# A step table revised in a two-layer transformer kernel: low halves on VectorE, the queries' bounce in halves, norms a step later, weight chunks dense

## The diff under test

The shared network's low halves (`shared_low`) move from GpSimd to VectorE, ahead of the gating of the next tile. The queries are stored by column blocks, each block's two sequences apart, with a semaphore for each sequence, and loaded a sequence at a time; the next turn's projections come one step earlier. The second norm's transposes come three steps after their output projection instead of two, except for the last of a turn. The first sum of the shared network gets a step of its own in the middle turns, and their logits go to step 47. In the last turn the 16 weight chunks have steps 0 to 15 instead of two steps in three. The drain has one more step.

```diff
     BACK = [SHARED_ITEMS + [("sum", i) for i in range(TP)] + [("logit", 0)] for p in range(TURNS - 1)]
     BACK.append([("logit", 0)] + SHARED_ITEMS + [("sum", i) for i in range(TP)])
     BANKED = len(BACK[0]) - 1
-    END = (TURNS - 1) * NU + 29 + len(BACK[-1])
-    FFN_AT = [(3, 5, 7, 9, 11)] + [(0, 1, 5, 6, 7, 8, 10, 11, 12, 13, 14, 15, 16)] * (TURNS - 1)
-    OUT_AT = [(14, 18, 23, 28)] + [(18, 21, 23, 28)] * (TURNS - 2) + [(17, 19, 21, 27)]
-    NORM_AT = [tuple(n + 2 for n in OUT_AT[p]) for p in range(TURNS - 1)] + [(19, 21, 23, 28)]
-    BACK_AT = [(31, 32, 33, 34, 35, 36, 37, 37, 38, 39, 40, 41)] * (TURNS - 1) + [tuple(29 + n for n in range(len(BACK[-1])))]
+    END = (TURNS - 1) * NU + 30 + len(BACK[-1])
+    FFN_AT = [(3, 5, 7, 9, 11)] + [(1, 2, 5, 6, 7, 8, 10, 11, 12, 13, 14, 15, 16)] * (TURNS - 1)
+    OUT_AT = [(14, 18, 24, 28)] + [(20, 22, 24, 28)] * (TURNS - 2) + [(17, 19, 21, 28)]
+    NORM_AT = [(17, 21, 27, 30)] + [(23, 25, 27, 30)] * (TURNS - 2) + [(19, 22, 23, 29)]
+    BACK_AT = [(31, 32, 33, 34, 35, 36, 37, 38, 39, 40, 41, 47)] * (TURNS - 2) + [(31, 32, 33, 34, 35, 36, 37, 38, 39, 39, 40, 41)] + [tuple(30 + n for n in range(len(BACK[-1])))]
...
                 ln_stats_at[b + 11 + half] = ln_at[b + 14 + half] = (p + 1, half)
-            for n, item in zip((17, 17, 19, 20, 22), (("xT", p + 1, 0), ("xT", p + 1, 1), ("q", p + 1, 0), ("q", p + 1, 1), ("kv", p + 1, 0))):
+            for n, item in zip((16, 16, 18, 19, 21), (("xT", p + 1, 0), ("xT", p + 1, 1), ("q", p + 1, 0), ("q", p + 1, 1), ("kv", p + 1, 0))):
                 early[b + n].append(item)
...
     LAST = NI - 3
-    def chunk_of(n):
-
+    def chunk_of(p, n):
+
+        if p == TURNS - 1:
+            return n if n < CHUNKS else None
         return None if n % 3 == 2 else n // 3 * 2 + n % 3
...
-    q_out = sem("q_out")
+    q_out = [sem(f"q_out{s}") for s in range(2)]
...
         def load_x(p):
             sp.dma_start(x_in[:, p % 2, :, :], dram["x"].rearrange("(u t p) n -> u p t n", t=TP, p=P)[p]).then_inc(x_got, 16)
-        def store_q(p):
-            sp.wait_ge(item_done.sem, item_done.at(0, number["q", p, DC - 1] + 1))
+        def store_q(p, c):
+            sp.wait_ge(item_done.sem, item_done.at(0, number["q", p, c] + 1))
             if p:
                 sp.wait_ge(q3_got[1], 48 * p)
-            for c in range(DC):
+            for s in range(2):
                 for i in range(2):
-                    sp.dma_start(dram["q_scr"][i, c * P:(c + 1) * P, :], qT[i][:, c, :].bitcast(F32)).then_inc(q_out, 16)
-            sp.wait_ge(q_out, 32 * DC * (p + 1))
+                    sp.dma_start(dram["q_scr"][i, c * P:(c + 1) * P, s * SEQ:(s + 1) * SEQ],
+                                 qT[i][:, c, s * SEQ:(s + 1) * SEQ].bitcast(F32)).then_inc(q_out[s], 16)
         def load_q(p, s):
+            sp.wait_ge(q_out[s], 32 * DC * (p + 1))
             if p:
                 sp.wait_ge(s_full.sem, s_full.at(0, (p - 1) * NU + (s + 1) * NU // 2))
             for r, i in enumerate((0, 1, 0)):
...
-        store_q(0)
+        for c in range(DC):
+            store_q(0, c)
         load_q(0, 0)
         load_q(0, 1)
         for g in range(ALL):
             p, n = divmod(g, NU)
             if n == 0 and p:
                 load_q(p, 1)
-            if chunk_of(n) is not None:
-                chunk(p * CHUNKS + chunk_of(n))
+            if chunk_of(p, n) is not None:
+                chunk(p * CHUNKS + chunk_of(p, n))
             if n == 5 and 0 < p < TURNS - 1:
                 sp.wait_ge(x1_ok.sem, x1_ok.at(0, TP * p))
                 load_x(p + 1)
             if n == 8 and p:
                 store_normed(p - 1)
-            if n == 17 and p:
+            if n == (18 if p + 1 < TURNS else 17) and p:
                 store_sum(p - 1)
-            if n == 18 and p:
+            if n in (19, 20) and p + 1 < TURNS:
+                store_q(p + 1, n - 19)
+            if n == 20 and p + 1 < TURNS:
+                load_q(p + 1, 0)
+            if n == 23 and p:
                 store_logits(p - 1)
-            if n == 20 and p + 1 < TURNS:
-                store_q(p + 1)
-                load_q(p + 1, 0)
...
-        def shared_low(p, m):
-            pool.wait_ge(hs_high.sem, hs_high.at(0, len(ST) * p + m + 1))
-            pool.tensor_tensor(sT[1][:, m, :], gated_s[:, m % 2, :], sT[0][:, m, :].bitcast(F32), ALU.subtract).then_inc(hs_low.sem, 1)
-
         def lows(items):
             for kind, p, i in items:
                 if kind == "ffn" and i % 2 == 0 and i:
                     hidden_low(p, i // 2 - 1)
         pool.sem_inc(h_low.sem, 2)
-        pool.sem_inc(hs_low.sem, 2)
...
@@ -536,12 +536,8 @@
                 if kind == "out":
                     inverse_root(stats_of(i), 1)
             lows(early[g])
-            for q, k in back_at.get(g, ()):
-                kind, i = BACK[q][k]
-                if (kind == "ffs" and i % 2 == 0 and i) or kind == "close":
-                    shared_low(q, i // 2 - 1)
-            if p < TURNS and chunk_of(n) is not None and p * CHUNKS + chunk_of(n) >= 2:
-                split(p * CHUNKS + chunk_of(n))
+            if p < TURNS and chunk_of(p, n) is not None and p * CHUNKS + chunk_of(p, n) >= 2:
+                split(p * CHUNKS + chunk_of(p, n))
...
@@ -576,7 +572,8 @@
                 m = i // 2 - 1
                 act.wait_ge(b_done.sem, b_done.at(0, at))
                 if m == 0:
-                    act.wait_ge(q_out, min(p + 1, TURNS) * 32 * DC)
+                    for s in range(2):
+                        act.wait_ge(q_out[s], min(p + 1, TURNS) * 32 * DC)
                 act.activation(sT[0][:, m, :], gated_s[:, m % 2, :], ACT.Copy).then_inc(hs_high.sem, 1)
...
+        dve.sem_inc(hs_low.sem, 2)
...
@@ -709,6 +707,11 @@
             kind, i = BACK[p][n]
             at = back_count(p, n)
+            if (kind == "ffs" and i % 2 == 0 and i) or kind == "close":
+                m = i // 2 - 1
+                dve.wait_ge(hs_high.sem, hs_high.at(0, len(ST) * p + m + 1))
+                dve.tensor_tensor(sT[1][:, m, :], gated_s[:, m % 2, :], sT[0][:, m, :].bitcast(F32), ALU.subtract)\
+                    .then_inc(hs_low.sem, 1)
             if kind == "ffs" and i % 2 == 0:
                 m = i // 2
                 dve.wait_ge(b_act.sem, b_act.at(0, len(ST) * p + m + 1))
...
     FLUSH = {(0, 0): (1,), (0, 1): (2,), (0, 3): (3,), (0, 5): (4,), (1, 0): (5,), (1, 1): (6,), (1, 2): (7,), (1, 3): (8,),
-             (1, 4): (9,), (1, 5): (10,), (2, 0): (11,), (2, 1): (12, 13), (2, 2): (14, 15, 16)}
-    assert layer["steps"] + 17 == layer["flushed"]
+             (1, 4): (9,), (1, 5): (10,), (2, 0): (11, 12), (2, 1): (13, 14), (2, 2): (15, 16, 17)}
+    assert layer["steps"] + 18 == layer["flushed"]
```

## The computation

```
xn = layernorm(x)
x = x + attn0(xn, Wqkv, out_w, causal) + ffn0(xn, wq_gate, wq_up, wq_down)
xn = layernorm(x)
x = x + attn1(xn, codes * scales, biases) + experts(xn, top 2 of 16) + shared(xn, sw1, sw2, sw3)
```

## Where the time went without the edit

| | before |
|---|---|
| median of 3 runs | 1253.6 us |
| profiled execution | 1250.44 us |
| its span | 1248.0 us |
| TensorE matmul busy | 1088.8 us (87%) |
| VectorE busy | 825.5 us (66%) |
| ScalarE busy | 688.1 us (55%) |
| GpSimd busy | 509.5 us (41%) |
| mean granted TensorE clock | 0.963 |

### Profiler output for the unedited kernel

The page is one execution under the profiler, slowest core; times in us unless marked ns, Lnnn a source line. Parts: engine busy times, 40 slices in busy tenths (PEclk is TensorE's granted clock), DMA queues, the critical chain, the costliest instruction groups (busy, mean ns, idle before and its releaser), DMA issues.

```text
span 1248.0 us, 21569 instructions
## 1 busy us (share of the span) xinstructions
PE 1088.8 (87%) x7522; PEld 1000.8 (80%) x7522; DVE 825.5 (66%) x1609; ACT 688.1 (55%) x1918; POOL 509.5 (41%) x578
## 2 busy tenths in 40 slices
PE   0588797887889756899999999999999999999997
PEld 0477686876878655688888999899999999999996
DVE  3557575665667543478877777676776677777775
ACT  1266464555557432355556666666666666655553
POOL 6345354446426430100077343444343443288600
PEclk9979898989999977999999999999999999999999
DMA  6464853574385323566244445444444544233220
GB/s 165 99 145 145 152 174 98 138 157 161 106 172 182 103 87 119 146 174 227 97 165 151 136 120 176 127 148 134 132 138 123 183 129 138 76 112 117 77 102 17
DMA packets 146509, 166.87 MB, mean 134 GB/s; under 512 B 14082, under 2 KB 110627, under 8 KB 146339
## 3 DMA queue, kind: packets, MB, share of 16 engines
q1 hardware_dynamic: 142786, 157.10, 43.7%
q0 software_dynamic: 3616, 8.40, 2.1%
HBM read 116.70 MB, written 48.76 MB: 133 GB/s over the span
## 4 chain that ended last, share of the span: by engine, by line
PE 57%; DVE 15%; issue 9%; POOL 9%; ACT 5%; DMA 2%; SPq 0%; DVEq 0%; POOLq 0%; ACTq 0%
PE ps_m L1639 21%; PE ps_s L1639 8%; PE ps_t L1639 4%; PE ps_b L1639 3%; POOL d_xs L1292 3%; DVE probs_a L1615 2%; PE ps_c L1639 2%; PE ps_t L1755 2%; PE ps_c L1755 2%; PE ps_b L840 2%; PE ps_t L899 2%; ACT probs_a L1404 2%; PE ps_m L840 2%; PE ps_m L972 1%; DVE neg_max_a L1607 1%
## 5 line engine op out<-in xcount | busy, mean ns | idle before, releaser
L1639 PE MATMUL ps_m<-xTa,w_qk 128*128 128x512 f32 x768 | 201.7, 402 | 12.5 <-DMA xTa<-d_xn1T 9.7
L1404 ACT ACTIVATE probs_a<-ps_s,neg_max_a 128x256 f32<-128x256 f32 x256 | 118.0, 473 | 142.6 <-DVE neg_max_a L1607 142.6
L1639 PEld LDWEIGHTS ps_m<-xTa,w_qk 128*128 128x128 f32 x768 | 139.0, 191 | 42.8 <-DMA xTa<-d_xn1T 9.9
L554 ACT ACTIVATE probs<-ps_s,neg_max 128x128 f32<-128x128 f32 (+1 forms) x256 | 104.8, 421 | 50.6 <-DVE neg_max L785 49.1
L1305 POOL CAST we_down<-raw_down_e 88x512 fp32r<-88x512 f32 x48 | 29.2, 609 | 229.7 <-DMA raw_down_e<-in_we_down 229.7
L1607 DVE TENSOR_REDUCE neg_max_a<-ps_s 128x2 f32<-128x512 f32 x128 | 88.1, 691 | 51.8 <-PE ps_s L1639 50.1
L562 ACT ACTIVATE pT<-ps_t 128x512 fp32r<-128x512 f32 x96 | 57.5, 599 | 116.8 <-PE ps_t L899 116.4
L1639 PE MATMUL ps_m<-w_v,xTa 128*128 128x256 f32 x768 | 106.5, 288 | 0.0
L1639 PE MATMUL ps_t<-pTa,v 128*128 128x256 f32 x768 | 103.5, 284 | 0.0
L1639 PE MATMUL ps_s<-kTa,qTa 128*128 128x256 f32 x768 | 102.9, 283 | 0.5 <-DVE kTa L1438 0.4
L1639 PEld LDWEIGHTS ps_s<-kTa,qTa 128*128 128x128 f32 x768 | 96.7, 191 | 1.1 <-DVE kTa L1438 0.9
(11 more groups left out here) (245 smaller groups left out, 2878.4 us busy)
## 6 DMA issues: line engine op xcount, KB each, us to landing
w_qk<-d_w_head SPq DMA_DIRECT2D x64, 512.0 KB, 3.9
raw_up<-in_we_up SPq DMA_DIRECT2D x48, 352.0 KB, 3.6
d_w_head<-parts SPq DMA_DIRECT2D x128, 128.0 KB, 2.2
raw_down_e<-in_we_down SPq DMA_DIRECT2D x48, 176.0 KB
codes<-in_w_codes SPq DMA_DIRECT2D x64, 128.0 KB
scales<-d_scales SPq DMA_DIRECT2D x64, 128.0 KB
q<-d_q_scr SPq DMA_DIRECT2D x24, 256.0 KB, 8.1
d_xs<-zeros SPq DMA_DIRECT2D x16, 384.0 KB, 5.7
```

What stands on the lines that cost most here:

```text
L554: last = act.activation(probs[:, g % 3, a * w:(a + 1) * w], ps_s[g % 2][:, a * w:(a + 1) * w], ACT.Exp, bias=neg_max[:, g % 2, a:a + 1], s ...
L1404: last = act.activation(probs[:, s, t, :], ps_s[s][:, t * SEQ:(t + 1) * SEQ], ACT.Exp, bias=neg_max[:, s, t:t + 1], scale=1.0, accum_out=s ...
L1639: last = pe.matmul(out, lhs[i], rhs[j], start=start and n == 0, stop=stop and n == 2, skip_group_check=True)
```

## Measured

New time over old: 0.9829, so faster.

The changed kernel takes 1230.64 us (median of 8 runs, 1227.91 to 1233.86); the kernel before took 1253.13 us beside it. The ratio is 0.9829 (0.9813 to 0.9844), so 1.7%, some 21 us, is gained. The profiled execution took 1230.29 us, its span is 1228.5 us, against 1248.0 us.

What follows compares the result with a forecast made beforehand. No engine is full in the first layer; TensorE, in fixed step order, loses time waiting. 44 us of waits less 3 us on VectorE, about two thirds kept, gives 28 us: 1225 us, range 1207 to 1244.

Steps and rivals of the forecast that it cites:

- 3 off for VectorE's new work: First layer, VectorE: 12 low halves at 0.75 us make 9 us of new work, of which a third may show, 3 us.
- Halves, 16 of 20.6 us: First layer, TensorE's wait for the shared network's low halves: moving them to VectorE and a later first sum gain 16 us.
- Input's wait, 8 of 9.7 us: TensorE's wait for the second layer's first transposed input: dense last-turn chunks let it load earlier, gaining 8 us.
- Norms, 12 of 22.9 us: First layer, TensorE's wait for normalised tiles: one more step, except for each turn's last tile, gains 12 us.
- Queries, 8 of 13.8 us: First layer, wait at the scores' mask matmul: storing queries by halves starts the store a step earlier, gaining 8 us.
- The cut by a third: Some of TensorE's gain runs into VectorE and ScalarE, in the same lockstep; about two thirds of the rest, 28 us, remains.
- A second layer that only starts earlier: Second layer: the change acts on the first layer only, so the second merely starts earlier; no gain of its own counted.
- The feared slowdown: VectorE behind ScalarE's copies costs 3 us per shared tile, dense chunks 10 us, only 9.7 us saved: 1290 us; slower 0.07.

## Review

### Why the prediction came out right, and where its steps did not

The forecast was 1225 us, the time is 1230.6 us. It named TensorE's waits in the first layer as what the change acts on, and that was right: up to the second layer they fell from 83.7 to 62.0 us. But it added up four terms, 16 us for the shared network's low halves (an activation minus its rounded copy), 12 for the normalised tiles, 8 for the queries' way through memory and 8 for the second layer's first input, took 3 off for VectorE's new work, cut the rest by a third, and counted on a second layer that only starts earlier. Of these steps only some stand.

**The main cause.** Two things made the gain. First, packing the last turn's weight chunks into its first 16 steps, which issues the second layer's first loads at 426 us instead of 464 us; with the chunks alone put back the kernel took 1244.41 us, ratio 0.9939 against 0.9829, 14 us of the 21. Second, the shared network's low halves being ready when the first sum comes, which takes both the move to VectorE and a step of its own for the sum (the first three turns' sums have one now): TensorE's wait was 20.6 us with neither, 16.4 us with the move but no step, 12.6 us with the step but on GpSimd, 2.6 us with both. With the step alone undone the kernel took 1241.12 us, with the move alone undone 1236.41 us. The parts don't add up, since each hides behind the others.

**Halves, 16 of 20.6 us: the size right, the reason mostly wrong.** 18.0 us went, but the move of engine was given the credit because one half takes 1.25 us on GpSimd and 0.75 us on VectorE and queues behind chunks there. VectorE alone took 4 us off. The chain from the last gating over ScalarE's copy to the subtraction ended after TensorE's arrival on either engine, as long as the sum stood in the step that closes it; the extra step was mentioned and not priced.

The Trainium skill, "GPSIMD Engine Reference", section 3.1, gives a two-input float32 add of length 2048 as 1.96 times slower on GpSimd than on VectorE. The traces agree roughly for these subtractions of 512 elements a partition: 1282 ns for one half on GpSimd before, 736 ns on VectorE after, 1.74 times.

**Input's wait, 8 of 9.7 us: right, and too small.** The whole 9.7 us went. Putting the chunks back showed a second gain that the prediction had no term for: the previous turn's residual was stored behind chunks in SyncE's queue, VectorE stood for that store, and 3.3 of the 4.2 us that TensorE waited for the context went with it. There is a third, small effect: after the wait TensorE's granted clock was low. The first six matmuls of the second layer took 2.93 us before the change, after 9.7 us of idling, and 1.55 us after it, without idling; with the old chunks in the new table, after 7.3 us of idling, they took 2.93 us again. The granted clock was 0.50 in the 2.93 us and 1.00 in the 1.55 us, the levels of 1.2 and 2.4 GHz. The Trainium skill, "TensorE: Matmul & The Clock Gate", Part 1, says that the default state is throttled and activity releases it; the trace agrees, since the next six matmuls of that shape took 1.55 us in the kernel before as well, at 1.00.

**Norms, 12 of 22.9 us: wrong.** A third step between the output projection and the norm's transposes, which ten of the sixteen tiles got, was read as slack for the transposes. Normalising stands in the same step of VectorE's order as the transposes in TensorE's, so both moved together, and the wait is still 22.0 us. For two tiles of each middle turn there is more to it. One of them in the trace of the changed kernel (start us, us, engine, line):

```profile
240.18 0.42 DVE L775 TENSOR_TENSOR x<-x_in,both_f 128x256 f32<-128x256 f32 x1
240.63 0.43 DVE L665 BATCH_NORM_STATS2 stats<-x 128x6 f32<-128x256 f32 x1
...
241.30 0.15 DVE L670 TENSOR_SCALAR var_eps<-mv 128x1 f32<-128x1 f32 x1
241.39 0.41 DVE L678 TENSOR_SCALAR xn_t<-x,mv,rstd 128x256 f32<-128x256 f32 x1
...
241.86 0.44 PE L967 MATMUL ps_m<-ident,xn_t 128*128 128x128 f32 x2 [1.33 <-DVE xn_t L678]
```

The tile's own residual was summed two steps earlier; what VectorE does here first is the next tile's residual sum and statistics, which the new table puts into the same step. TensorE waits 1.33 us for the end of that queue. With seven of the ten tiles put back to two steps, TensorE's wait at these transposes was 18.1 us and the time 1226.61 us. So the third step gives nothing. Whether it costs some 3 us is open: the intervals overlap (0.9778 to 0.9832 and 0.9813 to 0.9844), and TensorE's waits in the first layer are the same in sum (63.0 and 62.0 us).

**Queries, 8 of 13.8 us: wrong.** The wait grew to 18.0 us, 16.6 at the starts of the three later turns and 1.4 at the first. SyncE's issues around the end of the first turn, changed kernel:

```profile
127.61 0.87 SPq L420 DMA_DIRECT2D d_w_head<-parts  x2
...
129.69 3.85 SPq L434 DMA_DIRECT2D d_q_scr<-sT  x8
135.08 1.30 SPq L442 DMA_DIRECT2D q<-d_q_scr  x3
```

The second half of the queries was written by 125.5 us, but SyncE stood at a chunk until 127.6 us, and eight stores take 3.85 us to issue where four took 2.08; the load goes out at 135.08 us, before the change at 135.31 us. With the queries' part alone put back the three waits at the turns' starts sum to the same 16.6 us, and the kernel took 1232.71 us. So storing by halves brought nothing, and the growth from 13.8 us belongs to the rest of the table. The likely reason is that an output projection that stood ahead of the turn's end now stands behind it, so that TensorE arrives sooner and waits longer; no run moves that projection alone.

**The cut by a third: about right in the first layer, where it was meant.** The four waits fell by 24.4 us instead of 44, and the second layer started 15.3 us sooner, 63% of that. But the reason was only part of it. New waits for VectorE did appear (4 us more for the low probabilities, 3 us more for the sums), yet counting every wait of the layer TensorE still gained 21.7 us; 6.4 us of this went into TensorE's own busy time, 353.3 us against 346.9 for the same matmuls, at a granted clock of 0.91 against 0.92. Why, the runs leave open.

**A second layer that only starts earlier: not quite.** From its first matmul to the end it took 777.3 us before and 773.1 us after, 4.2 us for which the forecast had no term. 1.4 us of these are the first six matmuls; the rest is not explained (see the last section).

So the near hit is in part luck: of 44 us of waits, 20 that were forecast for norms and queries never came, halves and input gave 4 us more than counted, and the second layer added 4 us that the forecast had not counted on.

**The feared slowdown** did not come. The forecast's way to a slower kernel was that each of the 12 shared tiles would cost VectorE 3 us behind ScalarE's copies: it waits 5.5 us in all for them there, and TensorE 2.6 us for the halves. VectorE's busy time rose by 8.8 us, as forecast (9 us).

### What to carry to other kernels

In this step table a wait went away when its producer's step moved apart from its consumer's; moving both, or speeding up the producer inside the same step, left most of it. Before a wait is credited to a transfer or to an engine, look at what stands ahead of it in that engine's order: here SyncE's chunks held up a residual's store, the queries and the next layer's first load. What the last turn leaves undone decides when the next stage may load, so spread work evenly only where nothing waits for its end. And compare waits and time stage by stage: over the whole span 20.7 us of waits seemed to give 19.5 us nearly one for one, but 15.3 us came in the first layer and 4.2 us in the second.

### What was not expected of the hardware

The stretch from the second layer's first matmul to its fourth head took 6.1 us longer before the change, at a lower mean granted clock. It is tempting to put this down to the 9.7 us of idling ahead of it. The kernel with the old chunks in the new table speaks against that. The stretch before, after, and in that kernel (from and to us, us, busy us of TensorE's matmuls, its weight loads, VectorE, ScalarE and GpSimd, TensorE's mean granted clock, the DMA share, GB/s):

```profile
470.70:538.50 67.80, 54.43 (x298) 46.37 (x298) 30.21 (x57) 20.55 (x50) 5.25 (x9) 0.87 0.45 131
```

```profile
455.40:517.10 61.70, 48.52 (x300) 41.12 (x298) 32.64 (x61) 19.98 (x50) 1.40 (x6) 0.97 0.44 134
```

```profile
471.23:535.30 64.07, 50.73 (x299) 43.17 (x299) 32.08 (x60) 20.14 (x50) 1.40 (x6) 0.93 0.46 140
```

With 7.3 us of idling ahead of it, it took 64.1 us at 0.93 there. Without idling it took 64.2 us at 0.92 with the queries' part put back, 64.3 us at 0.92 with seven norms at two steps, and 66.1 us at 0.90 in the kernel with only the halves moved and the chunks packed. So of these 6.1 us the runs show only the 1.4 us of the first six matmuls to follow the idling; the granted clock in the rest of the stretch differs from kernel to kernel with and without it, and why stays open.
